# Edge attention of a graph network: the two one-hot compares of each group, computed on ScalarE as Relu(1 - |difference|)

## The chip, the core and the metric

The kernel runs on one NeuronCore of a Trainium2 chip, as one launch. The core has a matrix engine (PE, its weight loads are PEld), VectorE (DVE), ScalarE (ACT), GpSimd (POOL) and SyncE (SP), each with its own instruction stream; they meet at semaphores. Transfers are done by 16 DMA engines that SP and POOL feed. The metric is the device time of the launch in microseconds.

## What is computed

Two layers of a graph network over 6,250 nodes of 128 features and 100,000 edges. The first (L0, a GATv2 pair with batch norms) is not touched. The second (L1) is this:

```python
rows = edge_index[0]          # src
cols = edge_index[1]          # dst
q = (embeds[rows] @ qTrans).reshape(e, h, hd)      # 8 heads of 16
k = (embeds[cols] @ kTrans).reshape(e, h, hd)
v = (embeds[cols] @ vTrans).reshape(e, h, hd)
att = jnp.clip(jnp.einsum('ehd,ehd->eh', q, k), -10.0, 10.0)
expAtt = jnp.exp(att)
attNorm = jax.ops.segment_sum(expAtt, rows, num_segments=n)[rows]
att = expAtt / (attNorm + 1e-08)
res = jax.ops.segment_sum((att[:, :, None] * v).reshape(e, d), rows, num_segments=n)
```

## The kernel before

The edges are sorted by source node and laid out in tiles of 128, so that all edges of a tile belong to one block of 128 nodes. `edge_attention` goes over 208 groups of G = 4 tiles, with U = 4 groups unrolled in a loop body. Of every edge the low seven bits of its source (its place in the block) are known in two layouts: `lo_src`, a column per tile with the edge on the partition, and `lo_slot_src` in DRAM, which SP broadcasts to all partitions as `lo_bc`, with the edge along the free side.

For a group g the steps are:

- SP, `load` (L1743 to L1751): lo_bc and the gather's indices for one of four buffers, after the gathers four groups earlier have landed and their `picks` are done.
- POOL, `gather` (L1729 to L1736): four indirect DMAs, one per tile, of 128 rows of 256 floats (k and v). The buffer `kv[s]` is one of four, so the gathers of g wait for `weighed` of g - 4.
- DVE, `picks` (L1796 to L1800): a 128x512 one-hot matrix, node of the block on the partition, edge along the free side: lo_bc compared with the partition's number. Two buffers.
- PE, `look` (L1757 to L1766): four matmuls of `pick` with the block's q rows, so each edge gets its q in a PSUM bank. Two banks.
- DVE, `multiply` (L1808), `reduce` (L1816), `clip` (L1821): k times q, sums over 16, clip. Two buffers.
- ACT, `weights` (L1786): exp of 128x32. It is all that ACT does in this stage.
- DVE, `weigh` (L1833): v times exp, into `wv`. It frees `kv[s]`.
- DVE, `places` (L921, in the helper `key_rows`): a second 128x512 one-hot, now with the edge on the partition and the node along the free side. Two buffers.
- PE, `sums` (L1768 to L1776): four matmuls of `place` with `wv`, which add up the edges of a node. One PSUM bank per tile, banks 2 to 5.
- DVE, `add` (L1850, four times): each tile's sums are added to `acc` at the block's column, which is read from a table into registers (`find_columns`).

The order on each engine is written by hand, as a list of stages with the number of groups that each runs ahead. A turn of DVE for group g is this:

```python
pipeline(dve, groups, [(2, multiply), (0, find_columns), (0, add(0)), (2, reduce), (0, add(1)),
                       (1, places), (0, add(2)), (2, clip), (4, picks), (0, add(3)), (1, weigh)], U, True)
```

PE's turn is look of g + 2, then sums of g; ACT's is exp of g; POOL and SP have one step each. Elsewhere in the kernel ACT already builds one-hot rows by Abs and Relu, in the sort by source (L626 and L628, 125x800), and runs 128x128 activations with an operand per partition (L1308, a Copy with a scale per partition, in the first layer).

## Time and profile before

| | us |
|---|---|
| median of three runs | 7602.17 (7600.32 to 7609.46) |
| the profiled execution | 7608.55, its span 7606.7 |
| of the span: DVE busy | 6042.3 (79%) |
| PE busy | 5247.6 (69%) |
| POOL busy | 3912.6 (51%) |
| ACT busy | 3706.8 (49%) |
| all gathers of the edge attention, L1736 | 813.9 in 832 |
| compares of `places`, L921, and of `picks`, L1800, in that stage | 143.0 and 100.9 in 208 each |

A share of the span mixes stages. The edge attention is the stretch from about 6080 to 7515 us, and only that stretch bears on the change. In the rows below, a time in brackets behind an operation is what its engine stood idle before it, and the name behind the arrow is what is thought to have ended that.

### The profile page before, as it was taken

To read this page: it belongs to the slowest core of one execution; us is meant where nothing else is said; L and a number is where in the kernel's file an instruction comes from. 1 tells how busy PE (TensorE), PEld (TensorE's weight loads), DVE (VectorE), ACT (ScalarE), POOL (GpSimd) and SP (SyncE) were. 2 spreads that over 40 slices of the span, in tenths; PEclk is the share of its full clock that TensorE was granted. 3 is DMA by queue.
4 is the path that set the end of the run, shared out by engine and by line. 5 is a ranking of instruction groups with operands and counts; after the bars stand their busy time and mean duration, and the time that the engine had idled before them with its cause. 6 is when DMAs were issued, how large, how long until landed. Compare 5 with 4: busy or idle time off the path is not lost. (4 is left out here: it accounts for less than half of the span.)

```text
span 7606.7 us, 134164 instructions
## 1 busy us (share of the span) xinstructions
PE 5247.6 (69%) x20244; PEld 3036.8 (40%) x20245; DVE 6042.3 (79%) x16763; ACT 3706.8 (49%) x17817; POOL 3912.6 (51%) x3546
## 2 busy tenths in 40 slices
PE   3245455799946888898887788889887444445442
PEld 2244443233323444444445344444445244444342
DVE  9466667999947999999985899999998455555556
ACT  4011112300026999999973899999996300000000
POOL 0688888540004666666630566666662055555552
PEclk9999999999968999999998999999999667776776
DMA  0365664000024555555552455555553133333333
GB/s 11 43 76 80 78 79 56 1 1 0 0 81 124 139 139 139 139 140 139 139 88 68 130 139 139 140 137 140 139 138 59 54 98 96 97 97 95 95 96 61
DMA packets 440612, 705.63 MB, mean 93 GB/s; under 512 B 146470, under 2 KB 315464, under 8 KB 440146
## 3 DMA queue, kind: packets, MB, share of 16 engines
q0 software_dynamic: 185888, 481.62, 24.8%
q1 hardware_dynamic: 254642, 223.19, 14.8%
q14 instruction: 63, 0.52, 0.0%
q8 instruction: 19, 0.31, 0.0%
HBM read 668.31 MB, written 33.88 MB: 92 GB/s over the span
## 5 line engine op out<-in xcount | busy, mean ns | idle before, releaser
L1173 POOL DMA_INDIRECT feat_area<-xl_table,feat_area x1856 | 2012.5, 1084 | 2150.4 <-issue 1257.4
L1324 ACT ACTIVATE feat_area<-feat_area 128x130 f32<-128x130 f32 x5568 | 1644.8, 297 | 227.0 <-DVE feat_area L1377 165.5
L1234 PE MATMUL bank<-node_area,feat_area 128*128 x3712 | 1474.1, 520 | 389.7 <-DVE feat_area L1369 200.3
L1308 ACT ACTIVATE feat_area<-feat_area 128x128 f32<-128x128 f32 x4640 | 1442.2, 387 | 0.2 <-issue 0.2
L1247 PE MATMUL bank<-feat_area 128*128 128x390 f32 x3712 | 1405.8, 501 | 28.9 <-issue 7.0
L1736 POOL DMA_INDIRECT feat_area<-kv_table,feat_area x832 | 813.9, 978 | 911.6 <-DVE feat_area L1833 316.8
L564 POOL DMA_INDIRECT rec_by_dst<-feat_area,gather_col x800 | 1035.7, 1295 | 306.6 <-issue 284.3
L1324 ACT ACTIVATION_READ_ACCUMULATOR feat_area<-feat_area 128x1 f32 x5568 | 1041.6, 187 | 25.3 <-issue 24.7
L1234 PEld LDWEIGHTS bank<-node_area,feat_area 128*128 128x128 f32 x3712 | 637.5, 191 | 1034.9 <-issue 777.9
L1369 DVE TENSOR_TENSOR feat_area<-bank,feat_area 128x780 f32<-128x780 f32 x928 | 886.3, 955 | 66.7 <-remote 40.5
L1247 PEld LDWEIGHTS bank<-feat_area 128*128 128x128 f32 x3712 | 667.9, 190 | 601.1 <-issue 186.6
L1774 PE MATMUL bank<-feat_area 128*128 128x136 f32 x1664 | 372.1, 389 | 749.7 <-DVE feat_area L1833 716.7
L1377 DVE SCALAR_TENSOR_TENSOR feat_area<-feat_area 128x780 f32<-128x780 f32 x928 | 886.5, 955 | 0.0
L1786 ACT ACTIVATE feat_area<-feat_area 128x32 f32<-128x32 f32 x208 | 47.7, 229 | 1383.1 <-DVE feat_area L1821 851.9
L442 ACT COPY node_area<-bank 128x49 f32<-128x49 f32 x800 | 161.0, 201 | 995.2 <-PE bank L460 412.2
L769 PE MATMUL bank<-feat_area 125*128 125x416 f16 x3200 | 636.7, 343 | 8.6 <-DVE feat_area L729 8.6
L1774 PEld LDWEIGHTS bank<-feat_area 128*128 128x128 f32 x1664 | 316.9, 276 | 797.7 <-DVE node_area L1850 395.8
L1850 DVE TENSOR_TENSOR node_area<-node_area,bank 128x136 f32 x832 | 242.6, 292 | 475.2 <-issue 191.9
L460 PE MATMUL bank<-node_area 125*128 125x49 bf16 x800 | 176.3, 220 | 571.3 <-DVE node_area L516 281.4
L727 DVE TENSOR_SCALAR feat_area<-feat_area 125x128 f16<-125x128 f16 x1600 | 526.9, 457 | 0.2
L1416 DVE SCALAR_TENSOR_TENSOR node_area<-node_area,stays,bank 128x390 f32 x812 | 493.8, 608 | 16.8 <-PE bank L1247 16.0
L462 PE MATMUL bank<-node_area 128*125 128x49 f32 x1600 | 480.4, 418 | 0.0
(294 smaller groups left out, 7395.4 us busy)
## 6 DMA issues: line engine op xcount, KB each, us to landing
feat_area<-lo_slot SPq DMA_DIRECT2D x464, 128.0 KB
node_area<-in_dst SPq DMA_DIRECT2D x200, 250.0 KB
feat_area<-xl_table,feat_area POOLq DMA_INDIRECT x1856
feat_area<-lo_slot_src SPq DMA_DIRECT2D x208, 128.0 KB
node_area<-lo_edge SPq DMA_DIRECT2D x200, 125.0 KB
xl_table<-feat_area SPq DMA_DIRECT2D x98, 195.0 KB, 2.2
feat_area<-kv_table,feat_area POOLq DMA_INDIRECT x832
rec_by_dst<-feat_area,gather_col POOLq DMA_INDIRECT x800
```

The source lines that it names most:

```text
L564: pool.indirect_dma_start(k.rec_d, bass.IndirectOffsetOnAxis(ap=self.pos[:, c:c + 1], axis=0), self.pay[:, c, :], None).then_inc(self.writ ...
L727: nc.vector.tensor_scalar(self.to_lane[s][:, n * P:(n + 1) * P], self.iota[:, 0:P], self.lane_f[:, ds(c, 1)], self.piece[n][:, ds(c, 1)], ...
L769: last = nc.tensor.matmul(out[n][m], self.to_lane[s][:, n * P:(n + 1) * P], self.to_tile[s][:, m * half:(m + 1) * half], start=False, stop ...
L1173: pool.indirect_dma_start(ring[:, at:at + HE], None, k.xl, bass.IndirectOffsetOnAxis(ap=index[s // CG][:, n:n + 1], axis=0)).then_inc(gath ...
L1234: last = nc.tensor.matmul(pair[s % 2][:, u, 0:HE], pick[s // 2 % 2][:, c:c + P], k.node[:, ds(columns[0], HE)], start=True, stop=True)
L1247: last = nc.tensor.matmul(sums_in[s % 2], place[s % 2][:, u * P:(u + 1) * P], ring[:, at:at + HE], start=u == 0, stop=u == GS - 1)
L1308: last = nc.scalar.activation(row[:, 0:D], row[:, 0:D], ACT.Copy, scale=row[:, D:D + 1])
L1324: last = nc.scalar.activation(at, at, ACT.Copy, accum_out=score[s // CG][:, to:to + 1])
L1369: nc.vector.tensor_tensor(z[s % V].rearrange("p (u e) -> p u e", u=GS), pair[s % 2][:, :, 0:HE], ring[:, s * W:(s + 1) * W].rearrange("p ( ...
L1377: nc.vector.scalar_tensor_tensor(out=zu, in0=zu, scalar=0.0, in1=att_w.unsqueeze(1).to_broadcast([P, GS, HE]), op0=ALU.max, op1=ALU.mult). ...
L1736: pool.indirect_dma_start(kv[s][:, u * KV:(u + 1) * KV], None, k.kv, bass.IndirectOffsetOnAxis(ap=index[s][:, u:u + 1], axis=0)).then_inc( ...
L1774: nc.tensor.matmul(k.bank[2 + u][:, 0:VW], place[s % 2][:, u * P:(u + 1) * P], wv[s % 2][:, u * VW:(u + 1) * VW], start=True, stop=True).t ...
```

## The change

`picks` and `places` leave DVE. ACT computes both from |difference|, which is 0 where the numbers are equal and at least 1 otherwise, so Relu(1 - |difference|) is 1 or 0. `pick_rows` is an Abs over 128x512 (bias: minus the partition's number, in the new column `behind`, set once by DVE) and a Relu over 128x512. `place_rows` is four Abs over 128x128 (the column of lo_src as bias of each), and a Relu over 128x512. Between Abs and Relu lies a buffer `away`, one for each, and a semaphore of ACT's own.

ACT's turn for group g becomes exp of g, picks of g + 4, places of g + 1. DVE's turn loses both compares and keeps the rest in its order. `placed` is new: PE's sums wait for it besides `weighed`. The semaphore `picked` is now raised by ACT, for PE's look and SP's load.

```diff
+    away = [cut(G * P) for _ in range(2)]
+    behind = cut(1)
...
             def sums(j, s):
                 g = U * j + s
                 pe.wait_ge(weighed, g + 1)
+                pe.wait_ge(placed, g + 1)
...
-            pipeline(act, groups, [(0, weights)], U)
+            def pick_rows(j, s):
+                g = U * j + s
+                act.wait_ge(lo_ready[s], 16 * j + 16)
+                if later(g):
+                    act.wait_ge(picked, g)
+                nc.scalar.activation(away[0], lo_bc[s], ACT.Abs, bias=behind[:, 0:1]).then_inc(pick_away, 1)
+                if later(g, 2):
+                    act.wait_ge(looked, g - 1)
+                act.wait_ge(pick_away, g + 1)
+                nc.scalar.activation(pick[s % 2], away[0], ACT.Relu, scale=-1.0, bias=k.ones[:, 0:1]).then_inc(picked, 1)
+
+            def place_rows(j, s):
+                g = U * j + s
+                if later(g):
+                    act.wait_ge(placed, g)
+                for u in range(G):
+                    last = nc.scalar.activation(away[1][:, u * P:(u + 1) * P], k.iota_f[:, :], ACT.Abs, scale=-1.0,
+                                                bias=k.lo_src[:, ds(g * G + u, 1)])
+                last.then_inc(place_away, 1)
+                if later(g, 2):
+                    act.wait_ge(summed, G * g - G)
+                act.wait_ge(place_away, g + 1)
+                nc.scalar.activation(place[s % 2], away[1], ACT.Relu, scale=-1.0, bias=k.ones[:, 0:1]).then_inc(placed, 1)
+
+            act.wait_ge(flipped, 1)
+            pipeline(act, groups, [(0, weights), (4, pick_rows), (1, place_rows)], U)
...
+            nc.vector.tensor_scalar(behind, k.part_f[:, 0:1], -1.0, None, ALU.mult).then_inc(flipped, 1)
             nc.vector.memset(acc, 0.0).then_inc(cleared, 1)
...
-                nc.vector.tensor_scalar(pick[s % 2], lo_bc[s], k.part_f[:, 0:1], None, ALU.is_equal).then_inc(picked, 1)
...
-                key_rows(k, place[s % 2], k.lo_src, first, G)
...
-                                   (1, places), (0, add(2)), (2, clip), (4, picks), (0, add(3)), (1, weigh)], U, True)
+                                   (0, add(2)), (2, clip), (0, add(3)), (1, weigh)], U, True)
```

ACT's stream before, from the start of the stage into the loop: a table load, the exps of the first groups, and then the loop, of which one turn stands here (a register instruction holds a semaphore's value, L1786 is the exp).

```order
L1786 ACT_TABLE_LOAD
L1786 ACTIVATE feat_area<-feat_area 128x4x8 x4
L118 UNCONDITIONAL_BRANCH
L118 ISA
L1785 ISA
L1786 ACTIVATE feat_area<-feat_area 128x4x8
L1783 REGISTER_ALU
```

ACT's stream after, the first turn of the loop: L1791 is the exp, L1799 and L1803 the picks, L1810 the first of the four small Abs of the places (three more and the Relu of L1816 follow).

```order
L1790 ISA
L1791 ACTIVATE feat_area<-feat_area 128x4x8
L1796 ISA
L1798 REGISTER_ALU
L1799 ACTIVATE feat_area<-feat_area 128x512
L1801 REGISTER_ALU
L1802 REGISTER_ALU
L1803 ACTIVATE feat_area<-feat_area,ones 128x512
L1810 ISA
L1810 ACTIVATE feat_area<-iota_f,lo_src 128x128
```

One step per turn has become eight, with 15 instructions in a turn without a wrap, and the exp of the next group comes after them all.

DVE's stream before, the middle of a turn in the loop: from the second add (first row, L1850) over `places` (L921) and the third add to `clip` (L1821), `picks` (L1800) and the start of the fourth add.

```order
L1850 TENSOR_TENSOR node_area<-node_area,bank 128x136
L1826 ISA
L921 ISA
L921 TENSOR_TENSOR feat_area<-iota_f,lo_src 128x512
L1846 REGISTER_ALU
L1850 REGISTER_ALU x2
L1850 ISA
L1850 TENSOR_TENSOR node_area<-node_area,bank 128x136
L1821 TENSOR_SCALAR feat_area<-feat_area 128x32
L1800 TENSOR_SCALAR feat_area<-feat_area,part_f 128x512
L1846 REGISTER_ALU
L1850 REGISTER_ALU x2
```

DVE's stream after, from the second add (first row, now L1869) to the fourth add (last row); L1846 is `clip`.

```order
L1869 TENSOR_TENSOR node_area<-node_area,bank 128x136
L1865 REGISTER_ALU
L1869 REGISTER_ALU x2
L1869 ISA
L1869 TENSOR_TENSOR node_area<-node_area,bank 128x136
L1846 TENSOR_SCALAR feat_area<-feat_area 128x32
L1865 REGISTER_ALU
L1869 REGISTER_ALU x2
L1869 ISA
L1869 TENSOR_TENSOR node_area<-node_area,bank 128x136
```

L921 and L1800 and the register instructions ahead of them are gone; what stood around them moved together, and a turn that had 28 instructions in the listing has 24.

## Rows read from the trace of the kernel before

**Rows 1.** One line of the program, L1736: durations ns min/median/max, first and last start.

```profile
L1736 POOL DMA_INDIRECT feat_area<-kv_table,feat_area x832: 941/947/1462, 6085.1 to 7505.6; - x167
```

**Rows 2.** Busy time by engine in a stretch: PE, PEld, DVE, ACT, POOL, then PEclk, DMA.

```profile
6100.00:7500.00 1400.00, 653.15 (x3248) 598.10 (x3248) 804.88 (x2030) 46.78 (x204) 798.66 (x816) 0.71 0.36 96
```

**Rows 3.** Groups by line, 6000 to 7606: busy us, mean ns, idle before, releasers.

```profile
L1736 POOL DMA_INDIRECT feat_area<-kv_table,feat_area x832 | 813.9, 978 | 911.6 <-DVE feat_area L1833 316.8 <-DMA feat_area<-gather_src 304.0 <-issue 290.9
...
L1850 DVE TENSOR_TENSOR node_area<-node_area,bank 128x136 f32 x832 | 242.6, 292 | 475.2 <-issue 191.9 <-DMA xl_table<-feat_area 105.8 <-PE bank L1774 91.1
L921 DVE TENSOR_TENSOR feat_area<-iota_f,lo_src 128x512 f32<-128x512 f32 x208 | 143.0, 687 | 37.5 <-issue 26.5 <-DMA xl_table<-feat_area 10.5 <-PE bank L1774 0.2
...
L1800 DVE TENSOR_SCALAR feat_area<-feat_area,part_f 128x512 f32<-128x512 bf16 x208 | 100.9, 485 | 23.2 <-issue 22.7
L1786 ACT ACTIVATE feat_area<-feat_area 128x32 f32<-128x32 f32 x208 | 47.7, 229 | 1383.1 <-DVE feat_area L1821 851.9 <-DMA xl_table<-feat_area 350.9 <-issue 169.7
```

**Rows 4.** Timeline of DVE: start us, us, operation, count, idle before and its releaser.

```profile
6913.90 0.68 DVE L1833 TENSOR_TENSOR feat_area<-feat_area 128x512 f32<-128x512 f32 x1
...
6918.20 0.68 DVE L1833 TENSOR_TENSOR feat_area<-feat_area 128x512 f32<-128x512 f32 x1
...
6920.80 0.28 DVE L1850 TENSOR_TENSOR node_area<-node_area,bank 128x136 f32 x1
6921.02 0.69 DVE L921 TENSOR_TENSOR feat_area<-iota_f,lo_src 128x512 f32<-128x512 f32 x1
6924.61 0.30 DVE L1850 TENSOR_TENSOR node_area<-node_area,bank 128x136 f32 x1 [2.89 <-issue]
...
6925.38 0.48 DVE L1800 TENSOR_SCALAR feat_area<-feat_area,part_f 128x512 f32<-128x512 bf16 x1 [0.24 <-issue]
6927.10 0.30 DVE L1850 TENSOR_TENSOR node_area<-node_area,bank 128x136 f32 x1 [1.24 <-remote]
6927.31 0.68 DVE L1833 TENSOR_TENSOR feat_area<-feat_area 128x512 f32<-128x512 f32 x1
```

**Rows 5.** Timeline of POOL: first and eighth gather of a run, first of the next.

```profile
6915.36 0.94 POOL L1736 DMA_INDIRECT feat_area<-kv_table,feat_area  x1 [3.70 <-DVE feat_area L1833]
...
6924.19 0.95 POOL L1736 DMA_INDIRECT feat_area<-kv_table,feat_area  x1 [0.30 <-issue]
6928.77 0.95 POOL L1736 DMA_INDIRECT feat_area<-kv_table,feat_area  x1 [3.63 <-DVE feat_area L1833]
```

**Rows 6.** Timeline of PE: sums (L1774), then look (L1764).

```profile
6914.64 2.18 PE L1774 MATMUL bank<-feat_area 128*128 128x136 f32 x8 [5.27 <-DVE feat_area L1833]
6916.61 1.91 PE L1764 MATMUL bank<-node_area,feat_area 128*128 x8
```

**Rows 7.** Timeline of SyncE's queue: the loads of lo_bc (L1750) and index (L1751).

```profile
6923.83 0.02 SPq L1750 DMA_DIRECT2D feat_area<-lo_slot_src  x1
6925.31 0.02 SPq L1751 DMA_DIRECT2D feat_area<-gather_src  x1
6927.18 0.34 SPq L1750 DMA_DIRECT2D feat_area<-lo_slot_src  x1
6927.65 0.49 SPq L1751 DMA_DIRECT2D feat_area<-gather_src  x1
```

**Rows 8.** Busy time of DVE in two stretches of the same period.

```profile
6914.50:6921.70 7.20, 6.18 (x16) 0.58 0.31 91
6921.70:6927.10 5.40, 1.04 (x4) 0.71 0.44 122
```

**Rows 9.** Timeline of ACT elsewhere, and the page's group of L1308.

```profile
1419.05 0.96 ACT L626 ACTIVATE feat_area<-feat_area,iota_f 125x800 f32<-125x800 f32 x1 [0.99 <-DVE feat_area L663]
1420.04 0.96 ACT L628 ACTIVATE feat_area<-feat_area,ones 125x800 f32<-125x800 f32 x1
...
3001.06 1.55 ACT L1308 ACTIVATE feat_area<-feat_area 128x128 f32<-128x128 f32 x5
...
L1308 ACT ACTIVATE feat_area<-feat_area 128x128 f32<-128x128 f32 x4640 | 1442.2, 387 | 0.2 <-issue 0.2
```

14 lines of the change are left out of this document (4 added, 10 removed).

## The prediction

> **What bounds the kernel now.** The change touches one stage, the edge attention of the last layer, so I first looked for that stage's stretch and length. The gathers of L1736 run from 6085.1 to 7505.6 us of the span [rows 1], 832 or 208 groups of four, so one group takes (7505.6 - 6085.1) / 207.75 = 6.84 us. The window from 6100 to 7500 [rows 2] then says that no engine is full: DVE is busy 805 of 1400 us, POOL 799, PE 653, ACT 47. With 203 to 204 groups in it that is 3.95, 3.92, 3.20 and 0.23 us of each 6.84. So what counts is the order of the waits, and the busy shares alone cannot say what 1.17 us taken from DVE is worth.
>
> The groups by line [rows 3] show where DVE stands idle: 475.2 us ahead of the adds of L1850, and of that only 91.1 us wait for PE's sums. The rest, 1.8 us per group, has no releaser that makes sense ("issue", or a DMA of a table that was stored long before). POOL waits 316.8 us for the weighing multiply L1833, which frees the gather buffer.
>
> The timeline shows the pattern that repeats through the stage [rows 4]. The weighing of one group starts at 6913.90, the next at 6918.20 (4.30 us later), the next at 6927.31 (9.11 us later). Within the long step nothing is slow but the spaces between instructions: 2.89 us before an add whose sums had been ready, 0.24 before the compare L1800, 1.24 before the next add. Meanwhile POOL issues eight gathers in one go, from 6915.36 to 6924.19, some 1.25 us apart, then waits 3.63 us for the weighing at 6927.31 and starts the next eight at 6928.77 [rows 5]. So the period is 6928.77 - 6915.36 = 13.41 us for two groups, 6.70 us each; a few irregular places make the mean 6.84. PE needs 2.18 + 1.91 us at the half clock for a group [rows 6] and is over 6 us idle in the period. SyncE's queue shows the same gaps at the same time: its two loads stand 1.48 us apart at 6923.83 and 6925.31, and 0.47 us apart at 6927.18 and 6927.65 [rows 7]. I read this as a state in which every engine but POOL gets its next instruction late, some 0.7 us each (1.48 us for two steps of SyncE), from about the sixth gather of an uninterrupted eight until shortly after the eighth. In numbers: DVE is busy 6.18 of the 7.20 us before 6921.70, and 1.04 of the 5.40 us after [rows 8]. What causes the state the trace doesn't say. It goes with POOL's run of gathers and costs about 13.41 - 2 x 4.30 = 4.8 us per two groups.
>
> **What the change takes from DVE.** Per group one compare of 687 ns (L921) and one of 485 ns (L1800) go [rows 3], 1.17 us busy. Instructions overlap a little: L921 at 6921.02 [rows 4] begins 0.22 us after an add of 0.28 us, so each frees some 0.1 us less, together 1.0 us. Their own idle times, 37.5 and 23.2 us over 208 groups, are another 0.3 us. In the listing a turn shrinks from 28 to 24 instructions. Where all of it is on the path, the ordinary step of 4.30 becomes 3.3.
>
> **What holds that step then.** PE: sums, then look, then sums. From the start of the sums at 6914.64 to the look at 6916.61 are 1.97 us, the look takes 1.91 [rows 6], and 0.1 for the hand-over gives 4.0 us at the half clock. So of the 1.0 us only 0.3 is free in an ordinary step, and 4.0 is the new floor there (2.1 where PE is granted full clock, but the busy part of the period stands at the half).
>
> **What the change adds to ACT.** No row shows these exact shapes, so I interpolate. Abs with an operand per partition is L626, 954 ns at 800 elements; L628, the Relu of the same form, starts 0.99 us after it although it waits for its result, so the hand-over is 0.03 us. At 128 elements with one such operand an ACTIVATE lasts 387 ns, and five in a row 1.55 us, 0.29 apart [rows 9]. At 512 elements that gives 387 + (954 - 387) x 384 / 672 = 711 ns. A turn of ACT is: exp 0.23 [rows 3], Abs 0.71 + 0.03, Relu 0.71, four small Abs 3 x 0.29 + 0.39 + 0.03 = 1.29, Relu 0.71; 3.68 us, in 15 instructions, against 0.23 before. That is more than DVE saves, but ACT was 97% idle. The function table stays: the listing has one load ahead of the loop, 1.28 us once. The first picks no longer stand behind DVE's memset, and the first gathers hide both, so I put the beginning at nothing, within 3 us either way.
>
> **The wait it adds.** ACT works in order, so exp of a group now stands behind the picks four groups ahead and the places one ahead. The Relu of the picks waits for the look of the group two behind it, and the sums now also wait for the places. This closes a loop over two groups: sums and look 3.88, Relu 0.71, places 2.00, exp 0.23, weighing 0.68, hand-overs 0.2, together 7.7, or 3.85 us per group at the half clock. It lies just under PE's 4.0 and under POOL's four issues of 1.25 = 5.0, so by itself it doesn't bind; nor does it have much room. SyncE's loads wait for the picks of four groups earlier, which now come sooner, not later.
>
> **The sum.** Two ordinary steps of 4.0 instead of 4.30 and a late window of 4.8 us, of which the removed compare and the gap before it (0.48 + 0.24, less 0.1) fall away: 8.0 + 4.2 = 12.2 us for two groups, 6.1 each; against 6.70 that is 0.6 us. I don't take all of it: POOL's pauses shorten, so its runs and with them the late windows become longer. If a third group follows without a pause, the late stretch grows by 5 us per five of issue. I take 0.55 x 208 = 114 us. The profiled execution took 7608.55 us (span 7606.7), 6.4 above the median of 7602.17: 7608.6 - 114 = 7494, or 7488 beside the median. I write **7487**. The terms' bounds: nothing but PE's 0.3 us per group, 62 us; and DVE's full 1.3 us, 270 us. The likely case's own range is 7340 to 7550.
>
> **Rivals.**
> (1) POOL becomes the bound. If the late windows stay as they are and DVE and ACT do their turns in what is left, the gathers run on at 5.0 us per group: 1.84 x 208 = 383 us less, 7220. For it: no other engine is above 4.0 us. Against it: it needs uninterrupted gathers, and it is just in such runs that the others come late. 10%.
> (2) The late windows take it all. If a run of gathers simply goes on until DVE falls behind, the period stays 6.7 to 6.84 and the time 7590 to 7610. 12%.
> (3) Slower, by ACT in the late window. ACT had one instruction with its waits per group there, and now has 15; at 0.7 us each a turn that falls wholly into the window takes 10.5 us instead of 3.7, and exp, the sums and through the weighing POOL's next gather are all behind it. The loop is then 7.7 + 6.8 = 14.5 us for two groups, 7.25 each, 0.41 more than now: + 85 us, 7687. It decides from 13.68 - 7.7 = 6.0 us of lateness per two groups on ACT, nine late instructions of thirty. For it: 5.4 us of window per period is near that. Against it: ACT's turn begins after PE's look, in the clean part. 20%.
> The Trainium skill speaks for this one: ScalarE: Activation LUTs, section Rules for kernel authors, says to use VectorE and not ScalarE for relu and add. The rows agree on the engine time, 0.485 us for the compare on DVE against 1.42 on ACT; by the rule the change loses, near 7687, and by the rows it need not, near 7487, since ACT's time lies beside DVE's.
>
> **How the numbers follow.** Likely case 58%, rivals 10, 12 and 20%. For this kernel 0.2% is 15 us, about what a measurement tells from no change. Faster: 58 + 10 and a little of (2), 70%; same: 10%; slower: 20%. The range takes in the likely case with its bounds, (2) and most of (3), and leaves (1) and the far end of (3) out: 7340 to 7670. The likely case alone lies within 7340 and 7550.
>
> **What would show it.** Right: DVE about 2.8 us busy per group in this stage, ACT about 3.5 to 3.7, ordinary weighing steps near 4.0 us ended by PE, and the long step shorter, by 1 us or more. POOL's runs of eight may become runs of twelve. Rival (1): gathers 1.25 us apart nearly throughout, and DVE's multiply (L1808 now) waiting for them. Rival (2): the steps shorter but the long gaps grown by as much. Rival (3): DVE's weighing waiting for ACT's exp, and PE's sums for ACT's places, with idle time between ACT's instructions. I would be wrong from the start if the late windows had nothing to do with the gathers but with the number of instructions that all engines take: ACT adds 12 per group and DVE loses 4, and then the gaps would grow everywhere.

## The result, and the profile after

| | before, us | after, us |
|---|---|---|
| median of 13 runs each, taken together | 7611.19 (7590.04 to 7628.80) | 7640.81 (7627.23 to 7660.76) |
| the profiled execution | 7608.55, span 7606.7 | 7663.89, span 7662.0 |
| first to last gather of the edge attention | 1420.5 (6.84 a group) | 1437.7 (6.92 a group) |
| of the span: DVE busy | 6042.3 | 5851.5 |
| ACT busy | 3706.8 | 4354.6 |

The ratio is 1.0038 (95%: 1.0026 to 1.0051), so the change makes the kernel slower, by 0.38% or 29 us. The forecast was 7487 us and faster: the wrong side. The time lies inside the range (7340 to 7670), but only because the range reached far enough to the slow side; that is luck, not a forecast.

The gathers of the stage, in the form of [rows 1]:

```profile
L1740 POOL DMA_INDIRECT feat_area<-kv_table,feat_area x832: 940/946/1265, 6119.9 to 7557.6; - x167
```

They take 7557.6 - 6119.9 = 1437.7 us against 1420.5, 17 us more (one execution each). The other part of the difference between the two profiled executions lies ahead of the stage, which begins 6119.9 - 6085.1 = 34.8 us later in code that is the same. Of these, 31 us arise early, in the sort by destination, where the last L526 starts at 1312.0 us for 1281.4. Other kernels here with the same code up to the stage begin it anywhere from 6074.8 to 6099.0 us (e1 to e8), so much of this is the scatter of one execution. The medians put 29 us on the change and the stage 17; what the 12 between them are stays open.

Busy time by engine in the stretch of [rows 2], in the same columns:

```profile
6100.00:7500.00 1400.00, 643.43 (x3207) 590.23 (x3206) 605.94 (x1584) 671.72 (x1607) 754.60 (x797) 0.71 0.34 95
```

Both engines now have 8 instructions a group. DVE's 1584 are 198 groups, so it is busy 605.94 / 198 = 3.06 us a group (3.95 before); ACT's 1607 are 201, so 3.34 (0.23 before). The work moved as planned, DVE lost 0.9 us a group, and the stage got 0.08 us a group longer. The groups by line, in the columns of [rows 3], say where it went:

```profile
L1740 POOL DMA_INDIRECT feat_area<-kv_table,feat_area x832 | 787.7, 947 | 957.6 <-DVE feat_area L1852 338.2 <-issue 312.7 <-DMA feat_area<-gather_src 306.7
...
L1810 ACT ACTIVATE feat_area<-iota_f,lo_src 128x128 f32<-128x128 f32 x832 | 262.6, 386 | 0.0
L1869 DVE TENSOR_TENSOR node_area<-node_area,bank 128x136 f32 x832 | 245.1, 295 | 772.3 <-DMA xl_table<-feat_area 408.3 <-issue 198.5 <-PE bank L1779 159.8
L1803 ACT ACTIVATE feat_area<-feat_area,ones 128x512 f32<-128x512 f32 x208 | 150.1, 722 | 728.9 <-remote 509.4 <-PE bank L1768 209.8 <-issue 9.1
...
L1799 ACT ACTIVATE feat_area<-feat_area 128x512 f32<-128x512 bf16 x208 | 146.9, 706 | 10.5 <-DMA feat_area<-lo_slot_src 10.3
...
L1791 ACT ACTIVATE feat_area<-feat_area 128x32 f32<-128x32 f32 x208 | 44.3, 213 | 0.7 <-DVE feat_area L1846 0.7
```

DVE's idle time ahead of its adds was 475.2 us [rows 3] and is 772.3: 297 us more, when the compares had taken 143.0 + 100.9 us of work with 60.7 us of idle time ahead of them, 305 us together. The gap ahead of the adds grew by about what the compares had cost. It grew in two ways. The gaps of 0.7 us and less were 90.8 us in all and are 180.6; the longer ones, most of them in the late part of the period, were 384.1 and are 591.7. Only 159.8 us of the 772.3 are a wait for PE's sums by name; 408.3 are put down to stores of `xl_table`, the last of which was issued at 4195.6 us, and 198.5 to "issue". POOL's idle time barely moved, 957.6 for 911.6, and it waits for the weighing 338.2 us for 316.8. The waits by name, of the stretch from 6130 to 7550 (us in total, times, longest):

```profile
ACT feat_area L1803 <- remote: 509.4, 98, 14.5
DVE node_area L1869 <- DMA xl_table<-feat_area: 402.6, 175, 4.6
...
POOL feat_area L1740 <- DVE feat_area L1852: 338.2, 144, 7.0
...
PE bank L1779 <- ACT feat_area L1816: 6.3, 1, 6.3
```

ACT's new places hold PE's sums once in the whole stage, for 6.3 us. The 0.7 us of idle time ahead of the exp (above) say only that ACT always had other work when a clip was done: the exp does come later, 3.3 us after the end of its clip in the mean of the 208 groups, for 0.25 before. In the period below it is this:

```profile
6222.51 0.17 DVE L1846 TENSOR_SCALAR feat_area<-feat_area 128x32 f32<-128x32 f32 x1
...
6227.37 0.21 ACT L1791 ACTIVATE feat_area<-feat_area 128x32 f32<-128x32 f32 x1
```

But the weighing that needs this exp starts at 6233.13, and by the profile the weighing has no idle time ahead of it in any of the 208 groups; it starts 4.1 us behind the end of its exp in the mean (7.5 before), and 0.04 at the least. So no wait for the exp, and but one for the places, shows in the stage: the order of the waits on ACT is not where the time went.

One period of the timeline, in the columns of [rows 4]; L1740 are the gathers, L1852 the weighing, L1869 the adds, L1768 the look, L1803 ACT's Relu for the picks:

```profile
6219.04 0.68 DVE L1852 TENSOR_TENSOR feat_area<-feat_area 128x512 f32<-128x512 f32 x1
...
6220.48 0.94 POOL L1740 DMA_INDIRECT feat_area<-kv_table,feat_area  x1 [4.37 <-issue]
...
6223.18 0.68 DVE L1852 TENSOR_TENSOR feat_area<-feat_area 128x512 f32<-128x512 f32 x1
...
6225.42 1.05 PE L1768 MATMUL bank<-node_area,feat_area 128*128 x8
...
6228.28 0.69 SPq L1754 DMA_DIRECT2D feat_area<-lo_slot_src  x1
6229.24 0.95 POOL L1740 DMA_INDIRECT feat_area<-kv_table,feat_area  x1 [0.30 <-issue]
6230.10 0.30 DVE L1869 TENSOR_TENSOR node_area<-node_area,bank 128x136 f32 x1 [2.80 <-DMA xl_table<-feat_area]
6230.46 0.70 SPq L1755 DMA_DIRECT2D feat_area<-gather_src  x1
6232.25 0.30 DVE L1869 TENSOR_TENSOR node_area<-node_area,bank 128x136 f32 x1 [1.85 <-DMA xl_table<-feat_area]
6232.27 0.72 ACT L1803 ACTIVATE feat_area<-feat_area,ones 128x512 f32<-128x512 f32 x1 [4.07 <-remote]
6232.35 0.34 SPq L1754 DMA_DIRECT2D feat_area<-lo_slot_src  x1
...
6232.85 0.50 SPq L1755 DMA_DIRECT2D feat_area<-gather_src  x1
...
6233.13 0.68 DVE L1852 TENSOR_TENSOR feat_area<-feat_area 128x512 f32<-128x512 f32 x1
...
6234.59 0.94 POOL L1740 DMA_INDIRECT feat_area<-kv_table,feat_area  x1 [4.40 <-DVE feat_area L1852]
```

The pattern of [rows 4] and [rows 5] is all there (a releaser called "remote" or "issue" names no instruction). Two weighings 4.14 us apart (4.30 before), then one 9.95 us later (9.11). Eight gathers in one go, 6220.48 to 6229.24, the next at 6234.59, 1.46 us behind the start of the weighing that frees its buffer (6928.77 - 6927.31 = 1.46 before). The period shown is 14.11 us; over all runs of eight in the stage its mean is 13.89, and 13.67 before (if a run ends where POOL stands idle for over 1 us, 91 of 106 runs are of eight now, and 86 of 103 before). The late part is longer: the look of 6225.42 is done at 6226.5, but the Relu that waits for it starts at 6232.27, 5.8 us later, with ACT idle for the last 4.07 of them. SyncE's two loads are 2.18 us apart at 6228.28 and 0.50 apart at 6232.35. Two of DVE's adds fall into the late part, as before: with 2.80 and 1.85 us ahead of them now, and with 2.89 and 1.24, and a compare with 0.24 between them, in [rows 4].

The step of 4.14 us is not PE's own either: PE's next sums, at 6224.00, stand idle 0.34 us for the weighing. DVE has 0.51 us ahead of its first add, a wait for PE as in the step of 4.30 before, and 0.37 and 0.28 us ahead of two others, which the step before didn't have. In the program each add waits for the one before it, and register instructions stand between the two; with the compares gone, less work covers that time.

Busy time of DVE in two stretches of that period, as in [rows 8]:

```profile
6219.00:6224.70 5.70, 3.70 (x10) 0.50 0.26 72
6224.70:6232.00 7.30, 1.88 (x4) 0.97 0.44 124
```

In [rows 8] DVE had 6.18 us of work in the 7.20 us before the late part; here 3.70 in 5.70. It has 2 us of idle time there and the period ends no sooner, since what it waits for next comes late.

### The profile page after: what moved, and what is told of

Read it like the earlier page. It is cut to its first block and busy times, and to the rows that moved or that the text cites. A ratio compares the mean times of both kernels' runs of the same rounds, so it can differ in the third digit from the quotient of the medians.

```text
span 7662.0 us, 136213 instructions
## 1 busy us (share of the span) xinstructions
PE 5246.9 (68%) x20244; PEld 3038.3 (40%) x20245; DVE 5851.5 (76%) x16348; ACT 4354.6 (57%) x19273; POOL 3856.5 (50%) x3546
## 5 line engine op out<-in xcount | busy, mean ns | idle before, releaser
L1308 ACT ACTIVATE feat_area<-feat_area 128x128 f32<-128x128 f32 x4640 | 1442.0, 387 | 0.1
L1740 POOL DMA_INDIRECT feat_area<-kv_table,feat_area x832 | 787.7, 947 | 957.6 <-DVE feat_area L1852 338.2
L564 POOL DMA_INDIRECT rec_by_dst<-feat_area,gather_col x800 | 1001.3, 1252 | 372.8 <-issue 343.6
L1869 DVE TENSOR_TENSOR node_area<-node_area,bank 128x136 f32 x832 | 245.1, 295 | 772.3 <-DMA xl_table<-feat_area 408.3
L1803 ACT ACTIVATE feat_area<-feat_area,ones 128x512 f32<-128x512 f32 x208 | 150.1, 722 | 728.9 <-remote 509.4
L727 DVE TENSOR_SCALAR feat_area<-feat_area 125x128 f16<-125x128 f16 x1600 | 477.9, 384 | 0.5 <-issue 0.3
```

The lines of the kernel that those rows point to most:

```text
L564: pool.indirect_dma_start(k.rec_d, bass.IndirectOffsetOnAxis(ap=self.pos[:, c:c + 1], axis=0), self.pay[:, c, :], None).then_inc(self.writ ...
L1308: last = nc.scalar.activation(row[:, 0:D], row[:, 0:D], ACT.Copy, scale=row[:, D:D + 1])
L1740: pool.indirect_dma_start(kv[s][:, u * KV:(u + 1) * KV], None, k.kv, bass.IndirectOffsetOnAxis(ap=index[s][:, u:u + 1], axis=0)).then_inc( ...
```

## The experiments

The theory after this reading: the late part of the period ends by POOL's clock, about when its run of gathers has landed, so that DVE's saving is swallowed and ACT's added instructions only make the late part longer. The rivals: that ACT's new waits hold the path (e1, e15 take them away), that SyncE's loads or the bytes of the gathers make the others late (e4, e8), that the place of the weighing or the number of buffers sets the period (e9, e12). Of the kernels below, e1, e2, e3, e4 and e8 leave out work that the result needs, each the part named.

Fifteen kernels were run, on four chips. The kernel before took 7600.18 us (e1 to e4) and 7605.71 us (e5 to e8) on the first two, 7744.87 us (e9 to e12) and 7750.03 us (e13 to e15) on the others, so each ratio is against the runs of before on the same chip. The stage itself seems to be as long on the other two (e9 and e12 below have 6.82 and 6.85 us a group with a ratio of 1.000; the kernel before has no profile there). "Stage" is the time from the first start of a gather to the last, over 207.75 groups (207 with one gather a group), of the profiled execution. Where only one run was made there is no ratio; the runs of one kernel lie up to 1% apart.

| | median, us (runs) | ratio, 95% | stage, us a group |
|---|---|---|---|
| before (profile) | | | 6.84 |
| after (profile) | 7640.81 (13) | 1.0038, 1.0026 to 1.0051 | 6.92 |
| e1 no compares | 7588.44 (8) | 0.9981, 0.9967 to 0.9994 | 6.73 |
| e2 one gather, before | 7055.02 (1) | | 4.11 |
| e3 one gather, after | 6996.22 (1) | | 3.86 |
| e4 no loads | 7523.71 (1) | | 6.48 |
| e5 picks only | 7600.81 (10) | 0.9999, 0.9981 to 1.0017 | 6.80 |
| e6 places only | 7635.38 (7) | 1.0045, 1.0020 to 1.0070 | 6.94 |
| e7 spaced gathers | 7815.93 (4) | 1.0287, 1.0252 to 1.0322 | 7.82 |
| e8 short rows | 7647.10 (1) | | 7.00 |
| e9 early weighing | 7743.23 (10) | 1.0002, 0.9983 to 1.0022 | 6.82 |
| e10 early weighing, after | 7808.68 (4) | 1.0082, 1.0052 to 1.0112 | 7.20 |
| e11 loose | 7639.09 (2) | 0.9865, 0.9825 to 0.9906 | 6.45 |
| e12 eight buffers | 7751.63 (8) | 1.0005, 0.9984 to 1.0027 | 6.85 |
| e13 loose, after | 7660.65 (4) | 0.9888, 0.9865 to 0.9912 | 6.60 |
| e14 loose, again | 7649.35 (4) | 0.9873, 0.9850 to 0.9895 | 6.47 |
| e15 ACT beside | 7786.93 (10) | 1.0054, 1.0030 to 1.0077 | 7.17 |

### e1: DVE's saving with nothing added on ACT

Both compares are left out after the first two groups; the semaphore of the picks is raised by DVE alone.

```diff
...
-                nc.vector.tensor_scalar(pick[s % 2], lo_bc[s], k.part_f[:, 0:1], None, ALU.is_equal).then_inc(picked, 1)
+                if isinstance(g, int) and g < 2:
+                    nc.vector.tensor_scalar(pick[s % 2], lo_bc[s], ...).then_inc(picked, 1)
+                else:
+                    dve.sem_inc(picked, 1)
...
-                key_rows(k, place[s % 2], k.lo_src, first, G)
+                if isinstance(g, int) and g < 2:
+                    key_rows(k, place[s % 2], k.lo_src, first, G)
```

> The kernel before, with both compares left out after the first two groups (the one-hots of groups 0 and 1 are used again, so the attention's result is not the reference's); ACT does nothing new. Theory A (the late window belongs to POOL's run of gathers and swallows whatever DVE saves): two groups still take 13.4 us or a little more, 6.7 to 6.9 us per group, the total within 30 us of the kernel before. Theory B (DVE's 1.0 to 1.3 us per group were on the path, and ACT's own turn ate them up in the changed kernel): 5.5 to 6.1 us per group, 150 to 270 us less.

Measured: 0.9981, and 22 us less in the stage: 0.1 us a group for 1.17 us of work taken away, as theory A had it. Its gathers:

```profile
L1736 POOL DMA_INDIRECT feat_area<-kv_table,feat_area x832: 940/946/1449, 6092.2 to 7491.1; - x167
```

Its adds by line, whose idle time rose by 237 us although ACT does what it did before:

```profile
L1850 DVE TENSOR_TENSOR node_area<-node_area,bank 128x136 f32 x832 | 245.3, 295 | 711.8 <-DMA xl_table<-feat_area 405.5 <-issue 153.8 <-PE bank L1774 143.6
```

And one period of its timeline, weighings, gathers and adds:

```profile
6909.23 0.69 DVE L1833 TENSOR_TENSOR feat_area<-feat_area 128x512 f32<-128x512 f32 x1
...
6910.69 0.94 POOL L1736 DMA_INDIRECT feat_area<-kv_table,feat_area  x1 [3.69 <-DVE feat_area L1833]
...
6913.38 0.68 DVE L1833 TENSOR_TENSOR feat_area<-feat_area 128x512 f32<-128x512 f32 x1
...
6919.47 0.30 DVE L1850 TENSOR_TENSOR node_area<-node_area,bank 128x136 f32 x1 [2.57 <-DMA xl_table<-feat_area]
...
6922.32 0.30 DVE L1850 TENSOR_TENSOR node_area<-node_area,bank 128x136 f32 x1 [2.46 <-DMA xl_table<-feat_area]
6922.53 0.68 DVE L1833 TENSOR_TENSOR feat_area<-feat_area 128x512 f32<-128x512 f32 x1
...
6923.99 0.94 POOL L1736 DMA_INDIRECT feat_area<-kv_table,feat_area  x1 [3.61 <-DVE feat_area L1833]
```

The ordinary step is 4.15 us (6909.23 to 6913.38) for 4.30. PE doesn't fill it: its next sums stand idle 0.47 us for the weighing. Of DVE's idle time in it, 0.52 us are a wait for PE, as before, and 0.37 and 0.28 us stand ahead of two other adds, as in the kernel after. The long step is 9.15 us (to 6922.53), when it was 9.11 in [rows 4]: it has lost the compare, has two adds, 2.57 and 2.46 us late, and is as long as ever. The next run starts 1.46 us after the weighing, at 6923.99. So even with ACT out of the matter, most of the saving isn't there to be had. What it does bring shows in the place of the weighing that releases the next run: 11.96 us after the run's first gather in the mean of the runs of eight, for 12.22 before and 12.44 after.

### e2 and e3: one gather for each group, in both kernels

Only the first tile of each group is gathered, the rest of the buffer is set to zero once. The edit in both is this (line numbers and waits differ alike):

```diff
-                for u in range(G):
+                for u in range(1):
                     pool.indirect_dma_start(kv[s][:, u * KV:(u + 1) * KV], None, k.kv,
...
-                    sp.wait_ge(gathered[s], 16 * G * j)
+                    sp.wait_ge(gathered[s], 16 * j)
...
-                dve.wait_ge(gathered[s], 16 * G * j + 16 * G)
+                dve.wait_ge(gathered[s], 16 * j + 16)
```

> The kernel before with one gather per group in place of four (three quarters of k and v are not fetched, the result is not the reference's). Theory A: the late windows go with the long runs of gathers, DVE's ordinary step of 4.3 us sets the period: 4.2 to 4.6 us per group, 470 to 550 us less in total, and nearly no idle time with the releaser issue ahead of the adds. Rival C (the lateness comes from the number of instructions that all engines take, whoever issues what): idle time ahead of the adds stays near 1.8 us per group, 5.5 us per group or more.

> The changed kernel with one gather per group in place of four, as the run before this one. Theory A: without late windows the change is worth what the ordinary step says, 4.3 becomes 4.0 or less where PE sets it: 3.6 to 4.1 us per group, 50 to 150 us below the same edit of the kernel before. Rival D (ACT's turn with its waits is what holds the changed kernel): 4.3 us per group or more, no gain against the same edit of the kernel before, with the exp or the places as what is waited for.

Measured, the gathers of e2:

```profile
L1736 POOL DMA_INDIRECT feat_area<-kv_table,feat_area x208: 940/944/955, 6099.0 to 6949.3; - x104
```

Its adds by line:

```profile
L1852 DVE TENSOR_TENSOR node_area<-node_area,bank 128x136 f32 x832 | 240.9, 289 | 71.4 <-PE bank L1774 69.3 <-DVE node_area L1852 1.5 <-issue 0.6
```

The gathers of e3:

```profile
L1740 POOL DMA_INDIRECT feat_area<-kv_table,feat_area x208: 940/941/1270, 6091.4 to 6890.9; - x104
```

Its busy time by engine in the stretch from 6100 to 6850 us, in the columns of [rows 2]:

```profile
6100.00:6850.00 750.00, 480.59 (x3094) 420.74 (x3092) 575.54 (x1547) 646.80 (x1548) 181.93 (x193) 0.98 0.27 68
```

And its adds by line:

```profile
L1871 DVE TENSOR_TENSOR node_area<-node_area,bank 128x136 f32 x832 | 244.4, 294 | 191.3 <-issue 96.5 <-PE bank L1779 56.5 <-DVE node_area L1871 38.2
```

With a quarter of the gathers the late gaps are gone: before its adds DVE of e2 is idle 71.4 us, 69.3 of it a wait for PE by name, 0.6 "issue". The stage takes 4.11 us a group instead of 6.84, with the same work on DVE, PE and ACT. And here the change brings 850.3 - 799.5 = 50.8 us, 0.25 a group (one execution each). That is near the floor term of 0.3, but not for its reason. The term set PE at the half clock as the floor; e3 has PE at 0.98 of the full clock, busy 480.59 of 750 us, and its step is still 3.86. What eats the saving is in the adds' row: their idle time is 191.3 us for 71.4, 0.58 us a group more, of some 0.84 us that DVE is less busy (2.98 us a group, and 3.82 in the same stretch of e2). These are short gaps (4 of them are over 0.7 us, as in e2): the adds wait for one another, with no compare between them to cover it. ACT fills 646.80 of 750 us and holds up no one for long: PE's look waits for its Relu once, 8.0 us.

### e4: without SyncE's loads

SyncE loads the first four groups only; all others use those, and POOL and DVE wait for these loads alone.

```diff
-            pipeline(sp, groups, [(0, load)], U)
+            for g in range(U):
+                load(0, g)
```

> The kernel before with SyncE's loads of the first four groups only: every later group uses their indices and their lo_bc again (not the reference's result). All four gathers per group stay. Theory A (the gathers alone make the late window): 6.5 to 6.9 us per group as before. Rival E (SyncE's loads, which start when four gathers have landed and POOL is at the sixth, set it off): no late windows, POOL's issue sets the period, 5.0 to 5.5 us per group, 280 to 380 us less.

Measured: 6.48 us a group, 0.36 less, with the late gaps still there (435.9 us of idle time ahead of DVE's adds, for 475.2). The loads add to the late part and don't make it.

### e5 and e6: each half alone

Against the kernel after, e5 gives the places back to DVE (and PE's sums wait for `weighed` alone), e6 the picks:

```diff
-            pipeline(act, groups, [(0, weights), (4, pick_rows), (1, place_rows)], U)
+            pipeline(act, groups, [(0, weights), (4, pick_rows)], U)
...
-                                   (0, add(2)), (2, clip), (0, add(3)), (1, weigh)], U, True)
+                                   (1, places), (0, add(2)), (2, clip), (0, add(3)), (1, weigh)], U, True)
```

```diff
-            pipeline(act, groups, [(0, weights), (4, pick_rows), (1, place_rows)], U)
+            pipeline(act, groups, [(0, weights), (1, place_rows)], U)
...
-                                   (0, add(2)), (2, clip), (0, add(3)), (1, weigh)], U, True)
+                                   (0, add(2)), (2, clip), (4, picks), (0, add(3)), (1, weigh)], U, True)
```

> One half of the change: picks on ScalarE, places stay on DVE. Theory A' (the period is the run of eight gathers, some 11.5 us until signals and instructions come in time again, and what of DVE's turn is then left): in the order of before the picks stand ahead of the last add, in this tail, so to take them off DVE helps while to delay them on ACT costs nothing; weighing 11.9 to 12.1 us after the run's start, 6.70 to 6.80 us per group in the stage, 10 to 30 us less than before. Rival F (any added signal between engines is late in the window, and each part of the change adds its own): 6.86 to 6.90 us per group, half of the change's loss.

> The other half: places on ScalarE, picks stay on DVE; PE's sums wait for placed. Theory A': the places stand ahead of the window's worst part on DVE, so to take them off brings nothing, and what the change loses comes from here: 6.88 to 6.95 us per group, 10 to 30 us more than before, weighing 12.3 to 12.6 us after the run's start. Rival F: 6.86 to 6.90, the same as for the other half.

Measured: the picks alone make no difference (0.9999), the places alone give the whole loss (1.0045). The places are the half that takes more from DVE (687 ns for 485) and adds more to ACT: five instructions a group for two. If DVE's saving alone counted, they would stand the other way round.

### e7: runs of four

POOL starts a group's gathers only when those of the group before have landed.

```diff
                     pool.wait_ge(weighed, g - U + 1)
+                if s == 0:
+                    if reused(j):
+                        pool.wait_ge(gathered[U - 1], 16 * G * j)
+                else:
+                    pool.wait_ge(gathered[s - 1], 16 * G * j + 16 * G)
```

> The kernel before with one more wait: POOL starts a group's four gathers only when the four of the group before have landed, so no run is longer than four. Theory A (lateness needs more than four or five gathers in a row): the late windows go; POOL's turn is then about 5.0 plus 1.2 to 1.5 us for the landing, 6.2 to 6.6 us per group, 50 to 130 us less than before. Rival G (the rate of gathers or their bytes make it, not their run): windows stay, and the added wait makes the period longer, 7.2 us per group or more.

Measured: 7.82 us a group. The time is what rival G had (7.2 or more), the gaps are what theory A had: theory A put the landing at 1.2 to 1.5 us, and POOL stands idle 2.6 us. Its gathers, adds and multiply by line:

```profile
L1741 POOL DMA_INDIRECT feat_area<-kv_table,feat_area x832 | 875.3, 1052 | 1053.4 <-DMA feat_area<-kv_table,feat_area 420.5 <-issue 329.2 <-DMA feat_area<-gather_src 303.7
...
L1855 DVE TENSOR_TENSOR node_area<-node_area,bank 128x136 f32 x832 | 239.8, 288 | 12.6 <-issue 8.5 <-PE bank L1779 2.6 <-DVE node_area L1855 1.5
...
L1813 DVE TENSOR_TENSOR feat_area<-feat_area,bank 128x512 f32<-128x512 f32 x208 | 143.0, 688 | 826.5 <-DMA feat_area<-kv_table,feat_area 457.1 <-PE bank L1769 369.4
```

POOL's pause behind a run of four is 2.6 us in the mean; with 0.95 us for the gather itself, POOL goes on 3.5 us after the start of the last one. (In e2, where the profile gives the landing of the gathers, it comes 2.8 us after the issue in the median.) From the first of four to the fourth are some 4.3 us, so 4.3 + 3.5 = 7.8 is the period. And the gaps are gone: 12.6 us of idle time ahead of 832 adds, where before had 475.2. DVE waits openly instead, 826.5 us ahead of its multiply, for gathers and for the look. Runs of four with their landing waited for don't make the others late; runs of eight do.

### e8: as many gathers, a quarter of the bytes

Each gathered row is 64 floats instead of 256, and the rest of the buffer is set to zero once.

```diff
-                    pool.indirect_dma_start(kv[s][:, u * KV:(u + 1) * KV], None, k.kv,
+                    pool.indirect_dma_start(kv[s][:, u * KV:u * KV + 64], None, k.kv.rearrange("n (q d) -> (n q) d", d=64),
```

> The kernel before with gathered rows of 64 floats instead of 256, as many gathers and rows (other data than the reference's k and v, so the result is not the reference's). If the bytes in flight make the late window it goes: POOL's 5.0 us per group sets the period, 5.0 to 5.4. If issuing and the number of rows and completions make it, the period stays at 6.6 to 6.9 us per group.

Measured, in one run: 7.00 us a group, a little above the range expected, 473.2 us ahead of the adds. With a quarter of the bytes nothing gets better, so it isn't the bandwidth of the transfers; what is as before is the number of gathers and of their rows.

### e9 and e10: the weighing moved to the front of DVE's turn

If the time is set by where the weighing stands in the tail, moving it ahead of the adds should help. The kernel before (e9) and after (e10), with the sums waiting for the places too:

```diff
-            pipeline(dve, groups, [(2, multiply), (0, find_columns), (0, add(0)), (2, reduce), (0, add(1)),
-                                   (1, places), (0, add(2)), (2, clip), (4, picks), (0, add(3)), (1, weigh)], U, True)
+            pipeline(dve, groups, [(2, multiply), (1, weigh), (0, find_columns), (0, add(0)), (2, reduce), (0, add(1)),
+                                   (1, places), (0, add(2)), (2, clip), (4, picks), (0, add(3))], U, True)
```

> The kernel before with weigh moved from the end of DVE's turn to right behind multiply (the sums then also wait for a signal of the places, which stand behind it now). Theory A'' (POOL's next gathers wait for a weighing that stands behind adds whose signals come late; what counts is where weigh stands, not how long DVE's turn is): POOL gets its next buffer before the late window or early in it, its pauses of 3.6 us shrink and a group takes 5.6 to 6.4 us, 90 to 250 us less than before. Rival H (the state lasts while POOL issues, and DVE falls behind by as much as POOL runs on): longer runs, 6.7 to 7.1 us per group, no gain.

> The same move of weigh in the changed kernel. If A'' holds, DVE's turn without the compares and ACT's work beside it may now show: up to 0.25 us per group (51 us) below the same edit of the kernel before, as with one gather per group. If ACT's exp and places, which wait for signals in the late state too, are what holds it, no better than that edit or up to 0.1 us per group worse.

Measured: no difference in e9, and e10 is slower still, 7.20 us a group. What changed in e9 is the length of the runs: 56 of its 96 runs are of eight gathers and 22 of twelve (before: 86 of 103 of eight). That is rival H, longer runs and no gain. One run of twelve, its first and its last gather and the last instruction of DVE that is late:

```profile
6918.59 0.94 POOL L1737 DMA_INDIRECT feat_area<-kv_table,feat_area  x1 [2.80 <-issue]
...
6933.08 0.95 POOL L1737 DMA_INDIRECT feat_area<-kv_table,feat_area  x1 [0.30 <-issue]
...
6936.21 0.69 DVE L921 TENSOR_TENSOR feat_area<-iota_f,lo_src 128x512 f32<-128x512 f32 x1 [1.11 <-DMA feat_area<-gather_col]
```

In it the late part goes on as long as POOL does, and ends 3.1 us after the start of the last gather. The time is no shorter, so it seems that an earlier weighing lets POOL run on and that the late part takes back what this gives.

### e12: eight buffers

```diff
-    U = 4
+    U = 8
```

> The kernel before with U = 8: eight buffers for gathered rows, indices and lo_bc, so POOL may run eight groups ahead and no longer waits for the weighing after eight gathers. Rival H: runs of tens of gathers, lateness nearly always, DVE the bound at 6.7 to 8 us per group. If the state only comes at a run's sixth to eighth gather and passes: POOL's issue or DVE's ordinary turn sets the period, 5.0 to 5.6 us per group.

Measured: 1.0005, 6.85 us a group, and 94 of 102 runs are still of eight gathers. POOL fills the eight buffers once, and is then released again by two weighings in each period, as before: in one of e12's periods they start at 6905.77 and 6910.15, and its run at 6907.23. So the number of buffers doesn't make the length of the run.

### e11, e14 and e13: a small break in the run

The second gather of each group waits until the four of the group before have landed. POOL is one gather further than in e7 when it waits, so it waits less.

```diff
                 for u in range(G):
+                    if u == 1 and s > 0:
+                        pool.wait_ge(gathered[s - 1], 16 * G * j + 16 * G)
+                    if u == 1 and s == 0 and reused(j):
+                        pool.wait_ge(gathered[U - 1], 16 * G * j)
+                    if u == 1:
+                        pool.nop(nofuse=True)
                     pool.indirect_dma_start(kv[s][:, u * KV:(u + 1) * KV], None, k.kv,
```

> The kernel before, with POOL's second gather of a group waiting until all gathers of the group before have landed: a small break (some 0.2 us beyond the usual spacing, one gather stays in flight) every fifth gather, runs of eight otherwise as they were. If an unbroken backlog makes the state, the windows shrink: 6.0 to 6.6 us per group. If it needs a full stop with nothing in flight, as in the spaced run: 6.8 to 7.1 us.

> The loose kernel (compares on DVE, POOL's small break) once more, beside the run above on the same chip: 6.40 to 6.50 us per group in the stage, 65 to 110 us less than before.

> The changed kernel with POOL's small break of the loose run. With most of the late state gone, POOL and the landing of the gathers set the period (DVE waited 295 us for gathers there). Theory A: the change is then worth nothing or little, 6.35 to 6.5 us per group, within 25 us of the loose kernel with both compares on DVE. If the loss of the change comes from ACT's added signals making others late, it shrinks with the late state: at most 0.05 us per group. If ACT's turn itself is too long, it stays 0.08 or more above the loose kernel's 6.45.

Measured: 0.9865 and, on another chip, 0.9873 on the kernel before; 0.9888 on the kernel after. The stage takes 6.45, 6.47 and 6.60 us a group. The gathers in a part of e11's timeline:

```profile
6902.32 0.94 POOL L1742 DMA_INDIRECT feat_area<-kv_table,feat_area  x1 [0.30 <-issue]
...
6903.57 1.00 POOL L1742 DMA_INDIRECT feat_area<-kv_table,feat_area  x1 [0.30 <-issue]
...
6904.88 0.95 POOL L1742 DMA_INDIRECT feat_area<-kv_table,feat_area  x1 [0.30 <-issue]
...
6907.10 0.94 POOL L1742 DMA_INDIRECT feat_area<-kv_table,feat_area  x1 [1.28 <-DMA feat_area<-kv_table,feat_area]
```

Its adds and multiply by line:

```profile
L1856 DVE TENSOR_TENSOR node_area<-node_area,bank 128x136 f32 x832 | 240.9, 290 | 154.8 <-issue 95.3 <-PE bank L1780 33.1 <-DMA xl_table<-feat_area 20.7
L1814 DVE TENSOR_TENSOR feat_area<-feat_area,bank 128x512 f32<-128x512 f32 x208 | 142.6, 686 | 363.8 <-DMA feat_area<-kv_table,feat_area 336.3 <-remote 14.3 <-PE bank L1770 10.2
```

POOL stands idle 1.3 us after each four gathers, where the break was expected at 0.2 us beyond the usual 0.3, and the idle time ahead of the adds falls from 475.2 to 154.8 us. Some of it comes back as open waits ahead of the multiply, 363.8 us. The balance is 1.3% of the whole kernel: it is the fastest version here that leaves no work out, and it leaves both compares on DVE. With them on ACT (e13) the median is 11 us above e14 on the same chip, which four runs each, 21 and 45 us apart among themselves, don't settle; the stage is 27 us longer, in one execution each.

### e15: ACT's work without its waits

The kernel before, unchanged, and ACT computes the places once more into two buffers that nobody reads. Nobody waits for it, and it waits for nobody but itself.

```diff
-            pipeline(act, groups, [(0, weights)], U)
+            def beside(j, s):
+                g = U * j + s
+                if later(g):
+                    act.wait_ge(idle_row, g)
+                for u in range(G):
+                    last = nc.scalar.activation(spare[0][:, u * P:(u + 1) * P], k.iota_f[:, :], ACT.Abs, scale=-1.0,
+                                                bias=k.lo_src[:, ds(g * G + u, 1)])
+                last.then_inc(spared, 1)
+                act.wait_ge(spared, g + 1)
+                nc.scalar.activation(spare[1], spare[0], ACT.Relu, scale=-1.0, bias=k.ones[:, 0:1]).then_inc(idle_row, 1)
+
+            pipeline(act, groups, [(0, weights), (0, beside)], U)
```

> The kernel before, in which ACT also computes the places as the changed kernel does, into buffers that nobody reads: four Abs and a Relu per group behind the exp, signals only to itself; DVE keeps both compares and nobody waits for the added work, so the results are the reference's. If the change loses because ACT's instructions and signals delay other engines' in the late window: 6.90 to 6.98 us per group, 15 to 30 us more than before. If it loses by the order of the waits (exp behind places, sums waiting for placed, DVE's adds standing elsewhere when the window comes): 6.80 to 6.87, no difference.

Measured: 1.0054, slower by 42 us (23 to 60), 7.17 us a group in the profile. The side is that of the late window, the size is above what was expected of it (6.90 to 6.98, 15 to 30 us). Its adds and ACT's instructions by line:

```profile
L1796 ACT ACTIVATE feat_area<-iota_f,lo_src 128x128 f32<-128x128 f32 x832 | 263.8, 387 | 0.0
L1863 DVE TENSOR_TENSOR node_area<-node_area,bank 128x136 f32 x832 | 243.1, 292 | 597.1 <-DMA xl_table<-feat_area 309.5 <-issue 183.5 <-PE bank L1776 99.2
L1800 ACT ACTIVATE feat_area<-feat_area,ones 128x512 f32<-128x512 f32 x208 | 150.1, 722 | 6.7
```

Here ACT's Relu (L1800) stands idle for 6.7 us in all and holds nobody, and still the idle time ahead of DVE's adds rises from 475.2 to 597.1 us. ACT's work is 1.26 + 0.72 us a group on an engine that was 97% idle, and it costs the stage 0.33 us a group by this profile, 0.2 by the times. It isn't the exp, which stands behind this work on ACT: it starts 0.18 us behind its clip in the mean (0.25 before), has ended 4.2 us or more ahead of the weighing that needs it in all 208 groups, and the weighing has no idle time ahead of it. The long gaps ahead of the adds, those over 0.7 us, are 507.6 us for 384.1. That more work on ACT makes the late part longer is shown; by which path isn't. The signals, the instructions' fetching and the memory that ACT reads and writes were not taken apart.

## Why the prediction was wrong

**What bounds the kernel now: right.** The period of two groups, the eight gathers, the gaps in which all but POOL come late. e2 (one gather: no gaps), e7 (runs of four: no gaps), e8 (fewer bytes: the same gaps) and e9 (runs of twelve: a longer late part) bear out that they go with the run. That "every engine but POOL" is late shows for DVE, ACT and SyncE; PE, which waits for the weighing then, shows nothing of its own.

**What the change takes from DVE: right in the busy time, wrong in the idle time.** The busy time goes from 3.95 to 3.06 us a group, with 2.8 written. The compares' "own idle times" were counted as another 0.3 us of gain. The opposite came: the adds' gaps of 0.7 us and less grew from 90.8 to 180.6 us, 0.43 us a group (179.4 in e1), since the compares had covered the time from one add to the next.

**The new floor of 4.0 us in an ordinary step: near in number, wrong in its cause.** The step is 4.14 us in the period shown and 4.15 in e1, but PE stands idle 0.34 and 0.47 us in it, waiting for the weighing. It is DVE's turn, 3.0 us of work with 0.5 of a wait for the sums and 0.65 of the new short gaps. With one gather a group the change brings 0.25 us (e2 to e3) for the 0.3 of this term, and there PE has nearly the full clock, for which the prediction had a floor of 2.1. The agreement is luck.

**ACT's own times: right.** Abs 706 ns for 711, Relu 722, the small Abs 386 for 387, 3.34 us of busy time a group for 3.68 with hand-overs, and one table load. The Trainium skill, ScalarE: Activation LUTs, section What ACT_TABLE_LOAD costs, gives 280 ns + 0.833 ns an element for an ACTIVATE with its bias per partition; at 512 elements that is an estimate of 706 ns, and the row has 706.

**The sum: here it failed.** "Two ordinary steps of 4.0 instead of 4.30 and a late window of 4.8 us" takes the window as a fixed cost that stands beside the steps, so that whatever leaves the steps leaves the period. It is not beside them: it is tied to the clock of POOL's run. The run starts 1.46 us after a weighing; its late part ends about when the last of eight gathers has landed, 8.83 + 2.8 = 11.6 us after the first started by e2's figure, and 8.83 + 3.5 = 12.3 by e7's; and the weighing that releases the next run stands behind that end. The last late add or Relu stands 11.74 us after the run's start in [rows 4, 5], 11.79 in the kernel after and 11.63 in e1, and with a run of twelve in e9 the lateness lasts on to 17.6 us. That the landing ends it is concluded from these times; no run moved the landing alone. So of a period of 13.7 us some 11.7 are POOL's eight gathers with their landing, 1.46 the release, and the rest lies between the two. What DVE does sooner in the first 5 us only makes it wait longer for the end of the run. e1 shows it without ACT: 1.17 us of work a group taken away, 0.1 us gained, where the sum had 0.6 with the two compares' full 1.3 as its upper bound. The prediction noted that "POOL's pauses shorten, so its runs and with them the late windows become longer", and took off 8% for it. The pauses didn't shorten (4.40 us for 3.63 in the periods shown) and the runs stayed at eight; it was the wait for the end of the run that grew. Many longer runs came only in e9 and e10 (22 and 18 of twelve).

**The ACT work at nothing: the second failure.** "ACT's time lies beside DVE's" was true of the engines and false of the late part. e1 gains 22 us in the stage, the change loses 17, so ACT's part costs 39 us, 0.19 a group (43 us by the two ratios). e6 puts it with the places, and e15 shows that they cost as much when no one waits for them (42 us).

**Rival (2), the windows take it all: its sign came true.** The ordinary steps shortened, the period didn't, and the gaps grew by as much (475.2 to 772.3 us). Its mechanism, that POOL runs on until DVE falls behind, didn't: the runs stayed at eight. It was given 12% and a time of 7590 to 7610; with ACT's 39 us on top, that is where the kernel is.

**Rival (3), slower by ACT in the window: the right side, not its path.** It had exp, the sums and the weighing queue behind ACT's late instructions, and 85 us. The exp did come later, 3.3 us behind its clip for 0.25, but no weighing waited for it, and PE's sums waited for the places once, 6.3 us. The closest line of the prediction was its last: "the gaps would grow everywhere" if they had to do with the number of instructions that all engines take. That is half true: it is the gathers that make the window (e2, e7), and more instructions on ACT lengthen it (e15); whether by their number, the runs don't tell. The rule of the Trainium skill (ScalarE: Activation LUTs, section Rules for kernel authors), relu and add on VectorE and not on ScalarE, gave the right side here; the engine's time as such isn't why, since ACT had it to spare.

**Rival (1), POOL at 5.0 us a group:** nothing came near it in a kernel with all its gathers; the best stage is 6.45 (e11).

**The chances.** 70% for faster rested on a sum in which the one term that no row explained was held constant. A wait whose cause the trace doesn't say should have been let go both ways, and the second rival deserved far more than its 12%.

## What to carry to other kernels

When a gap has a releaser that makes no sense, ask what it is tied to before adding it to a sum: here it is tied to POOL's run of gathers, so that an edit of that run shortens the kernel (by 1.3%, with a pause of 1.3 us after each four), and 1.17 us a group less on the busiest engine brings 0.1. Work that goes can also have covered a wait, which then shows (the short gaps ahead of the adds). A kernel that leaves out the work that an edit would move (e1) gives the most that moving it can bring. And an engine that is 97% idle is not free: more instructions on it made the late stretch longer though no one waited for them (e15).

## What the runs showed of the hardware

- POOL issues indirect gathers 1.25 us apart. In runs of four whose landing is waited for they leave the others alone (e7: 12.6 us of gaps ahead of the adds over the whole stage). In runs of eight, DVE, ACT and SyncE go on late from about the sixth (in the period of [rows 5] it starts at 6921.70, and DVE's last instruction in time ends at 6921.71) until some 3 us after the start of the last; with twelve, until 3.1 us after the start of the twelfth (e9). In the period shown, ACT's Relu started 5.8 us after the end of the look that it waits for, and two loads of SyncE stood 2.18 us apart for 0.50 in the clear. The Trainium skill, Perfetto Trace Analysis, section Per-instruction lifecycle, says that the spread of a semaphore's new value isn't part of an instruction's window in the profile. That fits with the fact that no row holds this time; why it takes microseconds here no run shows.
- From the issue of an indirect gather of 128 rows of 1 KB to its landing were 2.8 us in the median with one gather a group (e2).
- Five more ACTIVATEs a group on an engine that was 97% idle, with results that no one reads, made the kernel 0.54% slower (0.30 to 0.77, e15).
- The late part isn't made by the bytes (e8), nor for the most part by SyncE's loads (e4), nor by the number of buffers (e12). Whether it is the gathers' descriptors, their completions or POOL's own traffic stays open; a run with 64 rows in a gather instead of 128, which would tell rows from gathers, was not made. Nor was the best length of the break looked for.
- Chips differ: the kernel before took 7600.18 and 7605.71 us on two, 7744.87 and 7750.03 on two others, 1.9% more. Most of it lies ahead of the edge attention, which starts between 6152.8 and 6219.0 us in e9 to e15 and between 6074.8 and 6119.9 in the other kernels; the stage is as long (1416.6 us in e9 and 1422.6 in e12, whose times equal those of the kernel before, for 1420.5).
